# Routing of the last expert layer inside the steps of the grouped attention

## The chip, the cores and the metric

The kernel runs on one core of a Trainium2 chip. The metric is the device time of one execution in microseconds (us), as the median of three runs.

## What is computed

A two-layer transformer on 16 x 256 tokens of width 256: a linear ("lightning") attention, an expert layer with 32 experts, a grouped softmax attention with 16 query and 4 key heads, and a second expert layer with 16 experts of which each token uses two, beside a shared expert. Each sublayer sees a layer norm of x and is added to x. The change concerns the last two:

```python
def _L1_attn_ref(x, ...):
    h = _rmsnorm(x, ln_weight)
    q, k, v = h @ q_project.T + q_bias, h @ k_project.T + k_bias, h @ v_project.T + v_bias
    ...
    attn = jax.nn.softmax(scores + mask, axis=-1)
    out = jnp.einsum('bgrqk,bgkd->bgrqd', attn, v)
    ...
    return out @ o_project.T

def _L1_ffn_ref(hidden_states, gate_w, w_gate_up, w_down, shared_gate_up, shared_down):
    logits = jnp.einsum('th,eh->te', x, gate_w)
    scores = jax.nn.softmax(logits, axis=-1)
    topk_w, topk_idx = jax.lax.top_k(scores, K)
    ...
    y = jnp.einsum('eti,eih,te->th', h, w_down, combine)
    y = y + _swiglu(x @ shared_gate_up, SI) @ shared_down

x = x + _L1_attn_ref(_layernorm(x, axis=-1), ...)
x = x + _L1_ffn_ref(_layernorm(x, axis=-1), ...)
```

## The kernel before

The 4096 tokens are 32 tiles of 128 (`NT`). Five stages follow each other, each a block of its own in which every engine has its own instruction stream, written out by hand; a block ends when all engines are done.

1. `lightning_phase` and 2. `ffn_phase` make the first layer. The change leaves them alone.
3. `grouped_phase` (L1003) makes the grouped attention in 16 steps of two tiles (one sequence). A step runs over heads, s = 0 to 19, with the engines skewed: TensorE (PE) does `scores` of head s, `transpose_probs` of head s-3, `attend` of head s-4, and on even s up to 10 projects a pair of query heads; ScalarE (ACT) does `exps`, `divide_by_sum`, copies of the projections (`copy_raw`) and `copy_probsT`; VectorE (DVE) does `maximum`, `invert_sum`, the rotary products (`rotated` on odd s, `rope_sum` on even s) and `low_attn`. The output projection comes in three parts: part 0 at s = 11, parts 1 and 2 at the end. Between them stands the tail of a step: keys, two query pairs and values of the next step. Every projection goes through two PSUM banks in turn, so each fill waits until the fill two places before has been read; the order of fills is given by the numbers `F_T, F_K, F_Q, F_V, F_OUT`. The loop has 8 turns of two steps, and its last turn prepares a 17th step that never comes.
4. `routed_phase` (L1506) calls `route` (L1541), then `run_experts` (L1918), then `fetch_back` (L2080). `route` takes the result of the attention from memory again, four tiles at a time (8 steps): `statistics`, `inverse_deviation` (GpSimd, POOL), `normalise`, transposes, split of the rows in a high and a low half, `logits` (L1686), softmax, the two largest (`choose`), `ranks` on PE, `place` (slots and weights), `scatter` (POOL: one indirect DMA for each tile and choice, L1643). Beside it the expert weights are split in halves, and at its end `make_table` and `find_results` (L1840 to L1883) make the list of 80 blocks of 128 rows and where each result lies.
5. `run_experts` does the 80 blocks (load, transpose, gate and up, gating, down, store), and `fetch_back` gathers the results and adds the shared expert.

Loads are issued by SyncE (SP) through `move_x` (L67), which loads two steps ahead and once more at the end.

Of the kernel before, what the change touches and what calls it, by code (L numbers as in the profile page):

```python
# [11 lines left out]
P = 128  # L12
C = 256
# [53 lines left out]
def move_x(sp, steps, tiles, src, dst, xin, results_at, loaded, result_ready, results, stored, behind=None, beside=None):  # L67
# [24 lines left out]
    load(0, 0)  # L92
    store(steps - 1, 1)
    sp.wait_ge(stored, 16 * (steps + 1))
    sp.wait_ge(loaded[0], 16 * (steps // 2 + 1))
# [907 lines left out]
def grouped_phase(nc, banks, w, weights_loaded, weights_value, split_loaded, next_weights, src, dst):  # L1003
# [14 lines left out]
    F_T, F_K, F_Q, F_V, F_OUT = 7, 8, 10, 13, (6, 12, 15)  # L1018
    FILLS = 16
# [6 lines left out]
    with ExitStack() as ctx:  # L1026
# [7 lines left out]
        xout = sb("xout", [P, T, C])  # L1034
# [58 lines left out]

        def rotate(eng, r, d, side):
# [8 lines left out]
        @block.sync  # L1103
        def _(sp):
            move_x(sp, STEPS, T, src, dst, xin, [xout[:], xout[:]], loaded, result_ready, 1, stored, next_weights)

        @block.gpsimd
        def _(pool):
# [26 lines left out]
            with pool.Fori(0, STEPS // 2) as i:  # L1135
                for u in range(2):
                    inverse_deviation(2 * i + u + 1)

        @block.tensor
        def _(pe):  # L1140
            def bank_free(loops, f):

                if loops is None:
                    if f >= 2:
                        pe.wait_ge(*((hT_ready, 1), (raw_ready, 1), (raw_ready, 2), (raw_ready, 3), (raw_ready, 4))[f - 2])
                    return
                k = f - PROLOGUE - 2
                if k == -2:
                    pe.wait_ge(v_ready, 2 * (loops + 1))
                elif k == -1:  # L1150
                    pe.wait_ge(result_ready, loops + 1)
                elif k in F_OUT:
                    pe.wait_ge(part_added, 2 * loops + F_OUT.index(k) + 1)
                elif k < F_T:
                    pe.wait_ge(raw_ready, loops * ROPES + ROPE_PROLOGUE + k + 1)
                elif k == F_T:
                    pe.wait_ge(hT_ready, loops + 2)
                elif k < F_V:
                    pe.wait_ge(raw_ready, loops * ROPES + ROPE_PROLOGUE + k - 1)
                else:  # L1160
                    pe.wait_ge(v_ready, 2 * loops + 3 + k - F_V)

            def transpose_hn(loops, f, n):
                pe.wait_ge(hn_ready, T * (n + 1))
                bank_free(loops, f)
                out = proj_banks[f % 2][:].rearrange("p (k t) -> p k t", k=KT)
# [7 lines left out]
            def project(loops, f, wt, pair):  # L1174

                bank_free(loops, f)
                for c in range(2):
                    ch = 2 * pair + c
                    for k, a, b in products:
                        last = nc.tensor.matmul(proj_banks[f % 2][:, c * TOK:(c + 1) * TOK], wt[a][:, k, ch * HD:(ch + 1) * HD],  # L1180
# [4 lines left out]
            def project_v(loops, f, j):  # L1185
                bank_free(loops, f)
                for k, a, b in products:
                    last = nc.tensor.matmul(proj_banks[f % 2][:], hT[a][:, k, j * P:(j + 1) * P], wv[b][:, k, :],
# [34 lines left out]
            def project_out(t, part):  # L1223
                f, (first, end) = PROLOGUE + F_OUT[part], PARTS[part]
                pe.wait_ge(attn_copied, t * PAIRS + end + 2)
                bank_free(t, f)
                sums = [(hd, a, b) for hd in range(2 * first, 2 * end) for a, b in HALVES]
                for j in range(T):
                    for hd, a, b in sums:
                        at = (hd % 2) * TOK + j * P  # L1230
                        last = nc.tensor.matmul(proj_banks[f % 2][:, j * C:(j + 1) * C], attn[a][:, hd // 2 % HELD, at:at + P],  # L1231
# [20 lines left out]
            with pe.Fori(0, STEPS // 2) as i:  # L1252
                for u in range(2):
                    t = 2 * i + u
                    for s in range(HQ + 4):
                        if 3 <= s < HQ + 3:
                            transpose_probs(t * HQ + s - 3, s - 3)
                        if s < HQ:
                            if s == 0:
                                pe.wait_ge(roped, t * ROPES + ROPE_PROLOGUE - 1)  # L1260
                            elif s == 2:
                                pe.wait_ge(roped, t * ROPES + ROPE_PROLOGUE)
                            elif s % 2 == 0:
                                pe.wait_ge(roped, t * ROPES + ROPE_PROLOGUE + s // 2 - 1)
                            scores(t * HQ + s, s)
                        if s % 2 == 0 and s // 2 < PAIRS - 2:
                            project(t, PROLOGUE + s // 2, wq, 2 + s // 2)
                        if s == HQ - 4:
                            transpose_hn(t, PROLOGUE + F_T, t + 1)
                        if s == HQ:  # L1270

                            pe.wait_ge(hT_ready, t + 2)
                            project(t, PROLOGUE + F_K, wk, 0)
                        if s == HQ + 1:
                            project(t, PROLOGUE + F_K + 1, wk, 1)
                        if s == HQ + 2:
                            project(t, PROLOGUE + F_Q, wq, 0)
                        if s == HQ + 3:
                            project(t, PROLOGUE + F_Q + 1, wq, 1)
                        if s >= 4:  # L1280
                            attend(t * HQ + s - 4, t, s - 4)
                        if s == 11:
                            project_out(t, 0)
                    project_out(t, 1)
# [1215 lines left out]
```

## Time and profile before

| | |
|---|---|
| median of 3 runs | 2788.16 us (2788.1 to 2790.2) |
| the profiled execution's own time | 2792.93 us |
| its span, first to last instruction | 2791.1 us |
| PE busy | 2455.4 us, 88% |
| DVE busy | 1833.3 us, 66% |
| ACT busy | 1241.5 us, 44% |
| POOL busy | 289.9 us, 10% |
| mean granted TensorE clock | 0.938 |

The profiled execution is 4.8 us above the median. In 40 slices of 69.8 us, PE is at 9 tenths or more but for the first slice, one at the start of the grouped attention and slices 34 to 37, where it reads 7, 3, 3, 4 and the granted clock 9, 5, 5, 6. Matmuls are pipelined, so the durations of neighbours overlap and a busy PE is not PE at its peak; how long a series takes is read from start to start.

### The profile page before, as it was taken

The numbers are of one execution on the slowest core, as the hardware profiler recorded it, in microseconds if no ns is written. First come the engines' busy times: TensorE is split into PE (matmuls) and PEld (weight loads), VectorE is DVE, ScalarE is ACT, GpSimd is POOL, SyncE is SP. The second block draws the span as 40 slices with busy tenths as digits, with TensorE's granted clock in tenths as the row PEclk, the third lists the DMA queues.
The fourth block names the chain that finished last, engine by engine and source line by source line (L and its number), as shares of the span: only waits on it lengthen the run. The fifth ranks groups of instructions, "written<-read, shape, count | busy, mean of one in ns | idle before, by whom it ended". The sixth has DMA issues, their size and how long they took to land. (4 is left out here: it accounts for less than half of the span.)

```text
span 2791.1 us, 51843 instructions
## 1 busy us (share of the span) xinstructions
PE 2455.4 (88%) x17168; PEld 2176.2 (78%) x17168; DVE 1833.3 (66%) x4573; ACT 1241.5 (44%) x3422; POOL 289.9 (10%) x356
## 2 busy tenths in 40 slices
PE   6999499999999999959999999999999973349988
PEld 5777388888888888848888888888888873349977
DVE  5777666556556656557777777677777764466656
ACT  3222333333333333336676666666666651113422
POOL 3111200000000000000000000000000006520044
PEclk9999699999999999979999999999999995569999
DMA  4100804034044040040000000000000023223354
GB/s 186 37 30 23 301 1 155 23 134 155 2 155 155 1 156 16 1 189 9 9 9 9 9 9 9 9 9 9 9 10 16 9 55 123 88 79 124 124 167 150
DMA packets 91170, 193.00 MB, mean 69 GB/s; under 512 B 9548, under 2 KB 31308, under 8 KB 90060
## 3 DMA queue, kind: packets, MB, share of 16 engines
q1 hardware_dynamic: 84771, 172.92, 17.4%
q0 software_dynamic: 6144, 16.79, 1.8%
q8 instruction: 148, 2.42, 0.4%
q14 instruction: 107, 0.87, 0.1%
HBM read 72.23 MB, written 117.44 MB: 68 GB/s over the span
## 5 line engine op out<-in xcount | busy, mean ns | idle before, releaser
L357 ACT CAST f_h_high<-f_gated 128x256 fp32r<-128x256 f32 x384 | 142.6, 407 | 417.5 <-DVE f_gated L529 417.5
L512 DVE TENSOR_TENSOR f_gated<-f_silu,bank 128x512 f32<-128x512 f32 x193 | 132.7, 687 | 289.6 <-PE bank L264 247.2
L1313 ACT ACTIVATE ga_probs<-bank,ga_bias 128x128 f32<-128x128 f32 (+1 forms) x512 | 214.3, 431 | 184.7 <-DVE ga_bias L1444 182.8
L1197 PE MATMUL bank<-ga_kr,ga_q 128*128 128x128 f32 (+1 forms) x1024 | 239.7, 345 | 17.4 <-issue 12.0
L306 PE MATMUL bank<-down_low,f_h_high 128*128 128x256 f32 x768 | 219.0, 285 | 4.9 <-DVE f_h_low L535 4.9
L306 PE MATMUL bank<-f_down_high,f_h_low 128*128 128x256 f32 x768 | 216.5, 282 | 0.0
L306 PE MATMUL bank<-f_down_high,f_h_high 128*128 128x256 f32 x768 | 216.0, 281 | 0.0
L1321 ACT ACTIVATE ga_probs<-ga_probs,ga_rinv 128x128 f32<-128x128 f32 (+1 forms) x512 | 207.6, 466 | 0.0
L1098 DVE TENSOR_TENSOR ga_by_sin<-ga_raw,sin_q 64x512 f32<-64x512 f32 x260 | 178.2, 686 | 8.1
L344 ACT ACTIVATE f_silu<-bank 128x512 f32<-128x512 f32 x193 | 115.1, 596 | 138.6 <-PE bank L264 138.4
L1197 PEld LDWEIGHTS bank<-ga_kr,ga_q 128*128 128x128 f32 x1024 | 156.0, 193 | 24.4 <-issue 19.5
L1207 PE MATMUL bank<-ident,ga_probs 128*128 128x128 f32 x768 | 131.2, 280 | 42.0 <-ACT ga_probs L1321 38.0
L264 PE MATMUL bank<-f_hT_low,f_gate_high 128*128 128x512 f32 x386 | 155.6, 403 | 9.5 <-issue 4.5
L535 DVE TENSOR_TENSOR f_h_low<-f_gated,f_h_high 128x256 fp32r<-128x256 f32 x384 | 146.4, 423 | 26.2
L1231 PE MATMUL bank<-wo_low,ga_attn_high 128*128 128x256 f32 x512 | 147.8, 289 | 15.7 <-ACT ga_raw L1305 13.2
L1180 PE MATMUL bank<-ga_hT_low,ga_wq_high 128*128 128x256 f32 x520 | 158.9, 306 | 2.0 <-DVE wq_low L1412 2.0
L1219 PE MATMUL bank<-ga_probsT,ga_v 128*128 128x256 f32 x512 | 158.6, 392 | 0.0
L306 PEld LDWEIGHTS bank<-down_low,f_h_high 128*128 128x128 f32 x768 | 145.7, 190 | 14.6 <-DVE f_h_low L535 7.3
L264 PE MATMUL bank<-f_hT_high,gate_low 128*128 128x512 f32 x386 | 156.6, 406 | 0.0
L264 PE MATMUL bank<-f_hT_high,up_low 128*128 128x512 f32 x386 | 154.3, 400 | 0.0
L952 DVE TENSOR_TENSOR la_weighted<-bank,la_decay 128x384 f32<-128x384 f32 x256 | 126.0, 549 | 42.8 <-PE bank L788 42.4
L529 DVE TENSOR_TENSOR f_gated<-f_gated,f_by_unit 128x256 f32<-128x256 f32 x384 | 146.1, 422 | 11.2 <-issue 4.7
(337 smaller groups left out, 7424.2 us busy)
## 6 DMA issues: line engine op xcount, KB each, us to landing
rows_by_expert<-zeros SPq DMA_DIRECT2D x8, 9472.0 KB, 28.7
ex_xb<-rows_by_expert SPq DMA_DIRECT2D x80, 128.0 KB, 2.0
results_by_expert<-ex_y SPq DMA_DIRECT2D x80, 128.0 KB, 1.7
gu<-in_gu SPq DMA_DIRECT2D x1, 5632.0 KB, 25.8
f_xin<-x_after SPq DMA_DIRECT2D x9, 512.0 KB, 4.6
ga_xin<-x_after SPq DMA_DIRECT2D x17, 256.0 KB, 3.8
la_xin<-in_x SPq DMA_DIRECT2D x16, 256.0 KB, 2.6
x_after<-la_xout SPq DMA_DIRECT2D x16, 256.0 KB, 2.0
```

The source lines that it names most:

```text
L264: last = nc.tensor.matmul(banks_of[r][0:m], wt[a][:, k, j * P:j * P + m], hT[c][:, b, k, :], start=((k, a, c) == products[0]), stop=((k, a ...
L306: last = nc.tensor.matmul(y_banks[k // 2][:, (k % 2) * C:(k % 2 + 1) * C], h[a][0:m, r, k * P:(k + 1) * P], down[c][0:m, j, :], start=(j = ...
L357: nc.scalar.copy(h[0][0:m, r, at], gated[0:m, r, at]).then_inc(high_h_ready, 1)
L529: nc.vector.tensor_tensor(gated[0:m, r, at], gated[0:m, r, at], by_unit[0:m, u, at], ALU.mult).then_inc(whole_ready, 1)
L535: nc.vector.tensor_tensor(h[1][0:m, r, at], gated[0:m, r, at], h[0][0:m, r, at], ALU.subtract).then_inc(h_ready, 1)
L1098: return eng.tensor_tensor(by_sin[to, r], raw[frm, r], w[f"sin_{side}"][frm].unsqueeze(1).to_broadcast([half, 2, TOK]), ALU.mult)
L1180: last = nc.tensor.matmul(proj_banks[f % 2][:, c * TOK:(c + 1) * TOK], wt[a][:, k, ch * HD:(ch + 1) * HD], hT[b][:, k, :], start=((k, a, b ...
L1197: nc.tensor.matmul(s[:, c0:c0 + keys], qh[:, tile * P:(tile + 1) * P], kv[:, 0:keys], start=True, stop=False)
L1219: nc.tensor.matmul(out, v[:, 0, cols], probsT[:, hd % 2, 0:TOK], start=True, stop=False)
L1231: last = nc.tensor.matmul(proj_banks[f % 2][:, j * C:(j + 1) * C], attn[a][:, hd // 2 % HELD, at:at + P], wo[b][:, hd, :], start=((hd, a, ...
L1313: last = nc.scalar.activation(probs[:, r, c], s[:, c], ACT.Exp, bias=bias[:, r, tile:tile + 1], accum_out=rsum[:, r, tile:tile + 1])
L1321: last = nc.scalar.activation(probs[:, r, cols], probs[:, r, cols], ACT.Identity, scale=rinv[:, r, tile:tile + 1])
```

## The change

`grouped_phase` now routes the tiles of the step before inside each step. A class `Routing` holds tiles, semaphores and the parts of `route`, for two tiles at a time; the step calls them at fixed heads s. The attention's result stays in `xout` (one tile in SBUF, shared by both phases), so it isn't loaded again. Four fills of the two banks are added to a step (`rows0`, `rows1`, `logits`, `ranks`), and the order of fills becomes a list of names. The loop is 7 turns of two steps between a first step without routing and a last one (`more=False`) that no longer prepares a next. The stores of the rows (`rows_of`) move from SP to POOL. `run_experts` begins with the routing of the last two tiles and `make_table`; the splitting of the expert weights, one expert at a time, and `find_results` move into it, and `route` is gone. `make_table` gives every expert at least one block. `move_x` loads once less.

```diff
 class Routing:
+    def inverse_deviation(self, pool, n):
+        pool.wait_ge(self.var_ready, n + 1)
+        ...
+    def transposes(self, pe, n, k, bank):
+        pe.wait_ge(self.rows_ready, self.T * (n + 1))
+        for j in range(self.T):
+            last = self.nc.tensor.transpose(bank[:, j * P:(j + 1) * P], self.rows[:, j, k * P:(k + 1) * P], self.w["ident"][:])
+        ...
+    def logits(self, pe, n, bank):
+        pe.wait_ge(self.hT_ready, KT * (n + 1))
+        ...
+    def ranks(self, pe, n, bank):
+        pe.wait_ge(self.chosen_ready, n + 1)
+        ...
+    def scatter(self, pool, n, sorted_x, rows_of):
+        pool.wait_ge(self.idx_ready, n + 2)
+        for k in range(self.T):
+            for s in range(K1):
+                nc.gpsimd.indirect_dma_start(
+                    ...
+        nc.gpsimd.dma_start(rows_of[:, bass.ds(n * self.T, self.T), :], self.rows[:]).then_inc(self.rows_stored, 16)
+        pool.wait_ge(self.scattered, 16 * K1 * self.T * (n + 1))
+        pool.wait_ge(self.rows_stored, 16 * (n + 1))
 def grouped_phase(...):
-    F_T, F_K, F_Q, F_V, F_OUT = 7, 8, 10, 13, (6, 12, 15)
-    FILLS = 16
+    FILLS = ("q2", "q3", "q4", "rows0", "q5", "rows1", "q6", "logits", "q7", "out0", "T", "ranks", "k0", "k1", "q0", "q1", "out1",
+             "v0", "v1", "out2")
     def _(pool):
+                    routing.inverse_deviation(pool, t - 1)
+                    inverse_deviation(t + 1)
+                    routing.scatter(pool, t - 1, sorted_x, rows_of)
     def _(pe):
+                    if routes and s in (5, 7):
+                        route_rows(t, (s - 5) // 2)
+                    if routes and s == 9:
+                        routing.logits(pe, t - 1, bank_free(t, "logits")).then_inc(proj_ready, 1)
+                    if routes and s == 15:
+                        routing.ranks(pe, t - 1, bank_free(t, "ranks")).then_inc(proj_ready, 1)
     def _(act):
+                    if routes and s in (5, 7):
+                        routing.high(act, t - 1, (s - 5) // 2, bank)
+                    if routes and s == 11:
+                        routing.exps(act, t - 1)
     def _(dve):
+                    if routes and s == 0:
+                        routing.statistics(dve, n, xout)
                     if s % 2 == 1 and s // 2 < PAIRS - 2:
                         rotated(t, ROPE_PROLOGUE + s // 2)
+                    if routes and s == 3:
+                        routing.normalise(dve, n, xout)
+                    if routes and s in (6, 8):
+                        routing.low(dve, n, (s - 6) // 2, bank_of(t, f"rows{(s - 6) // 2}"))
+                    if routes and s == 10:
+                        routing.shift(dve, n, bank_of(t, "logits"))
+                    if routes and s == 12:
+                        routing.divide(dve, n)
+                    if routes and s == 13:
+                        routing.largest(dve)
+                    if routes and s == 14:
+                        routing.choose(dve, n)
+                    if routes and s == 16:
+                        routing.place(dve, n, bank_of(t, "ranks"))
                 ...
+                if routes:
+                    routing.number(dve, n)
                 dve.wait_ge(part_added, 2 * t + 1)
                 add_part(t, 1, xout[:]).then_inc(part_added, 1)
                 ...
+                if routes:
+                    routing.weigh(dve, n)
+            step(0, 0, 0, routes=False)
+            with dve.Fori(0, (STEPS - 2) // 2) as i:
+            ...
+            step(STEPS - 1, 1, STEPS // 2, more=False)
-def route(nc, sb, sem, ctx, banks, w, ...):
-    ...
 def run_experts(...):
     def _(sp):
+        sp.wait_ge(table_ready, 1)
+        sp.wait_ge(routing.scattered, 16 * K1 * NT)
     def _(pool):
+        routing.inverse_deviation(pool, LAST)
+        for e in range(4):
+            low_gu(e)
+        routing.scatter(pool, LAST, sorted_x, rows_of)
+        for e in range(4, E1):
+            low_gu(e)
     def _(dve):
+        ...
+        make_table()
+        routing.weigh(dve, LAST)
+        for e in range(E1 // 2):
+            low_down(e)
         low_x(0)
         low_x(1)
         for i in range(BLOCKS + 2):
+            if i < E1 // 2:
+                low_down(E1 // 2 + i)
+            if i == SHARED_AT:
+                ...
+            if i == SHARED_AT + 4:
+                find_results()
```

How the order moves, at three places. First DVE, heads 14 and 15 of a step (`ga_bias` is the maximum of a head, `ga_attn_low` the low half of an attention pair, `ro_` names the routing). Before:

```order
L1443 TENSOR_REDUCE ga_bias<-bank 128x1
L1444 TENSOR_REDUCE ga_bias<-bank 128x1
L1449 RECIPROCAL ga_rinv<-ga_rsum 128x2
L1406 REGISTER_ALU
L1407 TENSOR_TENSOR ga_attn_low<-bank,ga_attn_high 128x512
L1401 SCALAR_TENSOR_TENSOR ga_hT_low<-bank,ln_weight,ga_hT_high 128x256 x2
L1443 TENSOR_REDUCE ga_bias<-bank 128x1
L1444 TENSOR_REDUCE ga_bias<-bank 128x1
```

The same place with the change:

```order
L1701 TENSOR_TENSOR ga_attn_low<-bank,ga_attn_high 128x512
L1695 SCALAR_TENSOR_TENSOR ga_hT_low<-bank,ln_weight,ga_hT_high 128x256 x2
L61 REGISTER_ALU
L1157 MATCH_REPLACE ro_replaced<-ro_found,ro_probs 128x24 x2
L61 REGISTER_ALU
L1159 TENSOR_TENSOR ro_chosen_bf<-ro_replaced,ro_probs 128x32
L1160 TENSOR_TENSOR ro_chosen<-ro_replaced,ro_probs 128x32
L61 REGISTER_ALU
L1162 TENSOR_TENSOR ro_comb<-ro_chosen,ro_probs 128x32
L1736 TENSOR_REDUCE ga_bias<-bank 128x1
```

`choose` now stands between the low half of the next step's rows and the maximum of head 15. Second, PE around head 15 with the change (`ga_kr` are keys, `ga_probsT` the transposed probabilities):

```order
L1461 MATMUL bank<-ga_kr,ga_q 128x256
L1463 MATMUL bank<-masked,ident_bf 128x128
L1421 REGISTER_ALU
L1169 MATMUL bank<-ro_chosen_bf,earlier 128x32
L1171 MATMUL bank<-ro_chosen_bf,ones 128x16
L1174 MATMUL bank<-ro_chosen_bf,ones 128x16 x2
L1483 MATMUL bank<-ga_probsT,ga_v 128x256
L1484 MATMUL bank<-ga_probsT,ga_v 128x128
L1471 MATMUL bank<-ident,ga_probs 128x128 x3
L1444 MATMUL bank<-ga_hT_low,ga_wk_high 128x256
```

The four rank products stand before the attention of head 11, the transposes of head 13 and the key projection. Third, DVE at the start of `run_experts`, from the end of `make_table` to the first block:

```order
L2116 SCALAR_TENSOR_TENSOR table<-ex_expert,ex_begin 128x80
L2117 TENSOR_SCALAR table<-ex_expert 128x80
L1207 TENSOR_TENSOR ro_is_last<-ro_slot,ro_last_slot 128x32
L1209 TENSOR_TENSOR ro_is_last<-ro_is_last,ro_comb 128x32
L1211 TENSOR_TENSOR ro_comb<-ro_comb,ro_is_last 128x32
L1212 TENSOR_REDUCE ro_weights<-ro_is_last 128x2
L1214 TENSOR_REDUCE ro_weights<-ro_comb 128x2
L2139 TENSOR_TENSOR down_low<-down,ex_down_high 88x512 x8
L2058 TENSOR_TENSOR ex_hT_low<-bank,ex_hT_high 128x256 x2
```

The weights of the last tiles and eight halves of the down weights come between the table and the low half of the first block's rows.

## Rows read from the trace of the kernel before

**Rows 1.** Stages: stretch, length; busy us of PE, PEld, DVE, ACT, POOL; clock; DMA.

```profile
1220.00:2240.00 1020.00, 940.31 (x6776) 852.92 (x6776) 749.85 (x1692) 680.72 (x2196) 45.38 (x107) 0.99 0.04 15
2300.00:2450.00 150.00, 53.77 (x280) 49.67 (x280) 76.42 (x346) 28.74 (x30) 80.31 (x66) 0.50 0.31 106
2500.00:2650.00 150.00, 150.00 (x1128) 148.49 (x1127) 94.93 (x280) 60.38 (x212) 0.00 (x0) 1.00 0.39 125
```

**Rows 2.** Timeline where `route` begins and ends: start, duration, engine, line, idle before.

```profile
2286.32 0.35 SPq L75 DMA_DIRECT2D x_after<-ga_xout  x1
2288.74 0.81 SPq L1618 DMA_DIRECT2D ro_xin<-x_after  x2
...
2489.93 0.66 PE L1979 MATMUL bank<-gu_low,ex_hT_high 128*128 x1 [0.44 <-issue]
```

**Rows 3.** Timeline of DVE and ACT in one step of the grouped attention.

```profile
1456.17 0.75 DVE L1384 BATCH_NORM_STATS2 ga_stats<-ga_xin 128x6 f32<-128x256 f32 x2
...
1457.24 0.26 DVE L1443 TENSOR_REDUCE ga_bias<-bank 128x1 f32<-128x128 f32 x1
...
1462.38 0.29 DVE L1443 TENSOR_REDUCE ga_bias<-bank 128x1 f32<-128x128 f32 x1
...
1467.56 0.73 DVE L1395 TENSOR_SCALAR ga_hn<-ga_xin,ga_mv,ga_rstd 128x256 f32<-128x256 f32 x2
1468.21 0.28 DVE L1443 TENSOR_REDUCE ga_bias<-bank 128x1 f32<-128x128 f32 x1
...
1483.72 0.37 ACT L1313 ACTIVATE ga_probs<-bank,ga_bias 128x128 f32<-128x128 f32 x1 [0.20 <-DVE ga_bias L1444]
```

**Rows 4.** Timeline of PE in that step, and in the last step of the stage.

```profile
1459.52 0.55 PE L1207 MATMUL bank<-ident,ga_probs 128*128 128x128 f32 x3 [0.85 <-ACT ga_probs L1321]
...
1470.22 0.38 PE L1231 MATMUL bank<-wo_low,ga_attn_high 128*128 128x256 f32 x1 [0.17 <-DVE ga_attn_low L1407]
...
1483.51 0.36 PE L1180 MATMUL bank<-ga_hT_low,ga_wk_high 128*128 128x256 f32 x1
...
2279.59 0.39 PE L1188 MATMUL bank<-wv_low,ga_hT_high 128*128 128x512 f32 x1
...
2282.55 0.28 PE L1231 MATMUL bank<-wo_low,ga_attn_high 128*128 128x256 f32 x1
```

**Rows 5.** Timeline of the last two steps of `route` and of `make_table`.

```profile
2438.28 0.25 POOL L1635 TENSOR_SCALAR ro_veps<-ro_mv 128x4 f32<-128x4 f32 x1
2439.93 1.38 DVE L1765 TENSOR_SCALAR ro_rows<-ro_xin,ro_mv,ro_rstd 128x256 f32<-128x256 f32 x4 [3.79 <-DMA rows_by_expert<-ro_rows,idx]
2443.97 4.41 DVE L1888 TENSOR_TENSOR down_low<-down,down_high 88x4096 fp32r<-88x4096 f32 x1
2457.94 0.22 DVE L1780 TENSOR_TENSOR ro_shifted<-bank,ro_mx 128x64 f32<-128x64 f32 x1
2461.23 0.88 DVE L1888 TENSOR_TENSOR shared_gate_low<-shared_gate,shared_gate_high 128x704 fp32r<-128x704 f32 x1
2463.89 0.22 DVE L1811 TENSOR_TENSOR ro_slot<-bank,ro_next_slot 128x64 f32<-128x64 f32 x1
2466.40 0.17 DVE L1840 TENSOR_TENSOR ro_count<-ro_next_slot,first_slot 128x16 f32<-128x16 f32 x1
2475.80 0.20 DVE L1866 TENSOR_SCALAR table<-ro_expert 128x80 int32<-128x80 f32 x1
2479.88 0.23 DVE L1883 TENSOR_TENSOR result_at<-ro_places,ro_moved 128x64 int32<-128x64 f32 x1
```

**Rows 6.** Timeline of PE, router products of the first expert layer.

```profile
1140.78 0.26 PE L243 MATMUL bank<-f_router_high,f_hT_low 128*128 128x32 f32 x1
...
1141.90 0.26 PE L243 MATMUL bank<-f_router_high,f_hT_high 128*128 128x32 f32 x1
```

**Rows 7.** Groups by line: busy us, mean ns; idle before and its releasers.

```profile
L1643 POOL DMA_INDIRECT rows_by_expert<-ro_rows,idx x64 | 63.8, 997 | 76.3 <-DVE idx L1823 59.3 <-issue 15.5 <-DVE ro_mv L1756 1.5
```

**Rows 8.** Waits, 1400 to 2200 us (12 steps): us in total, times, longest.

```profile
PEld bank L1188 <- DVE ga_xout L1417: 4.2, 12, 0.4
```

More of the change, by code:

```diff
@@ L1174, in project @@
             def project(loops, f, wt, pair):
[L1176 removed]
+                bank = bank_free(loops, f)
                 for c in range(2):
@@ L1223, in project_out @@
             def project_out(t, part):
-                f, (first, end) = PROLOGUE + F_OUT[part], PARTS[part]
+                first, end = PARTS[part]
                 pe.wait_ge(attn_copied, t * PAIRS + end + 2)
-                bank_free(t, f)
+                bank = bank_free(t, f"out{part}")
                 sums = [(hd, a, b) for hd in range(2 * first, 2 * end) for a, b in HALVES]
@@ L1251, in _ @@
             pe.wait_ge(split_ready, 4)
-            with pe.Fori(0, STEPS // 2) as i:
-                for u in range(2):
[L1254 to L1284, printed above, removed]
-                    project_v(t, PROLOGUE + F_V, 0)
-                    project_v(t, PROLOGUE + F_V + 1, 1)
-                    project_out(t, 2)
@@ L1375, in _ @@
+                    step(2 * i + u + 1)
+            step(STEPS - 1, more=False)
         @block.vector
@@ L1919, in run_experts @@
+def run_experts(nc, sb, sem, ctx, banks, w, routing, xout, down_loaded, shared_loaded, names, shared_high, table, result_at,
+                sorted_x, sorted_y, rows_of, load_rest):
     RING, LAG = 4, 8
     D = HALF1
+    LAST = NT // routing.T - 1
+    SHARED_AT = E1 + 8
+    gu = sb("gu_high", [P, E1, KT, GU1], F32R), w["gu_low"]
+    down = sb("down_high", [P, E1, 2, C], F32R), w["down_low"]
+    scratch = sb("scratch", [P, NT * K1 * E1])
+    count, count_blocks, ends, shorter = (sb(name, [P, E1]) for name in ("count", "count_blocks", "ends", "shorter"))
+    expert, begin = sb("expert", [P, BLOCKS]), sb("begin", [P, BLOCKS])
+    moved = sb("moved", [P, NT * K1])
@@ L1999, in project_down @@
             last.then_inc(down_ready, 1)
+        for k in range(KT):
+            routing.transposes(pe, LAST, k, banks[k]).then_inc(rows_turned, 1)
+        routing.logits(pe, LAST, banks[2]).then_inc(logits_ready, 1)
+        routing.ranks(pe, LAST, banks[3]).then_inc(ranks_ready, 1)
         transpose_x(0)
         transpose_x(1)
+        pe.wait_ge(table_ready, 1)
         experts = {}
@@ L2031, in copy_h, with high_gu, high_down @@
             nc.scalar.copy(h[0][0:D, b % 2], h_banks[b % 2][0:D, 0:2 * P].rearrange("p (s t) -> p s t", s=2)).then_inc(high_h_ready, 1)
+        def high_gu(e):
+            nc.scalar.copy(gu[0][:, e], w["gu"][:, e]).then_inc(gu_high_ready, 1)
+        def high_down(e):
+            nc.scalar.copy(down[0][0:D, e], w["down"][0:D, e]).then_inc(down_high_ready, 1)
+        for e in range(4):
+            high_gu(e)
+        for k in range(KT):
+            act.wait_ge(rows_turned, k + 1)
+            routing.high(act, LAST, k, banks[k])
+        for e in range(4, 8):
+            high_gu(e)
+        routing.exps(act, LAST)
+        for e in range(8, E1):
+            high_gu(e)
+        act.wait_ge(down_loaded, 16)
+        for e in range(E1 // 2):
+            high_down(e)
         copy_x(0)
@@ new lines, in low_down @@
+        def low_down(e):
+            dve.wait_ge(down_high_ready, e + 1)
+            nc.vector.tensor_tensor(down[1][0:D, e], w["down"][0:D, e], down[0][0:D, e], ALU.subtract).then_inc(down_split, 1)
+        routing.statistics(dve, LAST, xout)
+        routing.normalise(dve, LAST, xout)
+        for k in range(KT):
+            routing.low(dve, LAST, k, banks[k])
+        dve.wait_ge(logits_ready, 1)
+        routing.shift(dve, LAST, banks[2])
+        routing.divide(dve, LAST)
+        routing.largest(dve)
@@ L2067, in _ @@
+        routing.choose(dve, LAST)
+        dve.wait_ge(ranks_ready, 1)
+        routing.place(dve, LAST, banks[3])
+        routing.number(dve, LAST)
+        make_table()
+        routing.weigh(dve, LAST)
+        for e in range(E1 // 2):
+            low_down(e)
         low_x(0)
```

954 lines of the change are left out of this document (474 added, 480 removed).

## The prediction

> **What bounds the kernel now.** I read the stages first. In the grouped attention PE is busy 940.31 of 1020 us at a granted clock of 0.99, DVE 749.85 and ACT 680.72: all three have little air [rows 1]. In `route` none has a load: of 150 us PE is busy 53.77, DVE 76.42, ACT 28.74, at a clock of 0.50, that is PE at 1.2 instead of 2.4 GHz [rows 1]. That stage is a chain of latencies. In the experts PE is dense (150.00 of 150) and DVE has slack, 94.93 [rows 1]. Then the boundaries: `route` runs from SP's first load at 2288.74 to the first block's product at 2489.93, 201.2 us [rows 2]. So the question is what the same routing costs when it lies between instructions of a loop that is nearly full, and how much of the 201.2 is left. For the first I read the timeline of one step, engine by engine. On DVE and ACT it is a closed loop: a head's maximum frees its exps, its probabilities free PE's transposes. Where it closes can be seen at PE, which waits 0.85 us for ACT's probabilities at 1459.52 and 0.17 for DVE's low half at 1470.22, and at ACT, which waits 0.20 for a maximum at 1483.72 [rows 3, 4]. So which engine ends a step changes inside the step: work on DVE counts in some heads and is hidden in others.
>
> **Part 1: `route` goes, -172 us.** What is left of the 201.2 is the routing of the last two tiles as one chain, from the same start: statistics 1.07 (1456.17 to 1457.24 [rows 3]); POOL's root 1.65 (2438.28 to 2439.93 [rows 5]); normalise 0.65 (1467.56 to 1468.21 [rows 3]); four transposes with both halves 1.8, an estimate from such instructions of 0.3 to 0.5; 12 products of the router 2.7, as 11 such starts took 1.12 over 10 intervals at full clock (0.112 each, 1140.78 to 1141.90 [rows 6]) and the clock here is half [rows 1]; softmax and choice 2.8, less than the 3.29 that four tiles took (2457.94 to 2461.23 [rows 5]); ranks 0.5; place up to the indices 1.5, of 2.51 with the weights (2463.89 to 2466.40 [rows 5]); `make_table` 10.5, as it took 9.6 (2466.40 to 2475.80 and its 0.20 [rows 5]) and gets five small instructions more; weigh 1.0; eight `low_down` 4.4, half of the sixteen experts' split, which was 4.41 for 4096 columns at a time, 8 experts (2443.97 [rows 5]); `low_x` 0.4. Sum 29.0, so 201.2 - 29.0 = 172. Hidden in it: the last four scatters, at 997 ns each on POOL plus issue, 1.3 us [rows 7], some 8 us with their landing, beside the 10.5 of `make_table`; the gate halves on POOL, likewise. If the down weights' load or their high halves aren't ready when `low_down` comes, 4 to 12 us of this come back; no row shows that load, 0 is taken because it can be issued at the start of the chain.
>
> **Part 2: no 17th preparation, -8.** The last step no longer projects values and keys for a step that never comes. There 12 products of 512 columns stood from 2279.59 to 2282.55, 2.96 us [rows 4], twice the width of the 48 smaller ones (5.9); with the transposes about 9, of which I take 8, since part lay under DVE. Bounds -3 (values alone) and -9.
>
> **Part 3: routing inside 15 steps, +67.** Per step, by place:
> - *Normalise at s = 3*, on DVE. From maximum to maximum the pair of heads took 5.14 without such an instruction (1457.24 to 1462.38) and 5.83 with it (1462.38 to 1468.21), +0.69 [rows 3]. Now the odd pair gets one too: +0.67.
> - *PE*: 4 transposes 0.45 and 12 products 1.34 by the pitch of [rows 6], and the ranks. Of this the transposes' first half lies before PE's wait of 0.85 [rows 4] and is absorbed; PE is dense from 1459.52 to 1470.22, where what is added counts: +1.55.
> - *Divide at s = 12*: three small DVE instructions before a maximum, +0.5 (estimate from DVE's 0.2 to 0.3 [rows 3, 5]).
> - *Choose at s = 14*: five small instructions, about 1.2 us, ahead of the maximum of head 15, for which ACT waited 0.20 already at 1483.72 [rows 3]; PE's key projections stand behind at 1483.51 [rows 4]. +1.0.
> - *Number in the tail*: before the sum that frees the bank of the last value projection, for which PE waited 4.2 us in 12 steps, 0.35 each [rows 8]. There is no slack, so +0.75.
>
> That is 4.5 for 14 steps, and 3.7 for the last, whose tail is gone: +67. At nothing: the statistics at s = 0 and weigh (DVE idles there; without that cover 1.07 and 1.0); low halves, shift and largest (DVE waits for PE in those heads; without cover 0.7 to 1 each); ACT's two high halves and one exps (idle by a third [rows 1]). POOL: the scatter waits on POOL for its landing, and behind it stands only the next step's root; four scatters, landing and the rows' store end well before it. POOL's whole scatter was 63.8 us of work [rows 7], 4 per step. SP loses the stores of rows and one load, and nothing waits longer for it.
> Bounds of a step: below 2.2 (PE's 16 x 0.112 and ranks 0.45, DVE all hidden), above 7.6 (every DVE instruction counts: 1.07 + 0.65 + 0.7 low halves + 2.8 + 2.4); that is +33 to +114.
>
> By the Trainium skill ("Perfetto Trace Analysis", Identifying the Most-Contended Engine) the engine of the highest occupancy is the one to judge by, with matmul busy time a poor measure of PE's headroom. By its first half PE's work alone would count, +33 in place of +67; DVE's place in the chain speaks against it, and no run so far shows the added work itself.
>
> **Part 4: splits inside the experts, +6.** 70 blocks took 150 us (280 instructions on DVE, four to a block), 2.14 each, with DVE busy 1.36 [rows 1]. A `low_down` of 0.55 in each of the first eight blocks fits: about 0.5 in all. The halves of the shared weights come as one burst at block 24, 2.6 us (2461.23 to 2463.89 [rows 5]), and `find_results` at 28, 4.1 (2475.80 to 2479.88 [rows 5]); each is longer than the 0.8 of slack in a block, and what rows are in store ahead takes off about one: 1.6 + 3.1, and 1 for a later catch-up. Bounds 0 (all absorbed by the buffers) and 9.
>
> **Sum.** -172 - 8 + 67 + 6 = -107. Against the profiled execution's 2792.9 that is 2686; this one lies 4.8 above the median of 2788.2, and from the median it is 2681. I give 2682.
>
> **Rivals.**
> - *PE alone counts* (2.2 a step): DVE is busy only 0.735 of the time [rows 1], so its instructions might all fall in gaps. Against it: ACT waits for maxima and PE for DVE's sums at two of the places of change [rows 3, 8]. -172 - 8 + 33 + 6 = -141: 2647. Chance 0.15. It is what the Trainium skill's rule above would give.
> - *DVE counts in full* (7.6 a step): the loop through maximum and exps is closed in every head, so nothing on DVE is free. For it: the pair with a normalise was longer by its whole length [rows 3]. Against it: DVE idles by a quarter. +114: 2728. Chance 0.17.
> - *Slower*: the routing's chain ends up in line on PE's queue. PE does its work in order, and now logits wait for both engines' halves, and ranks for the choice. If these come late, PE stands at the wait with attention and keys queued behind it, and everything else follows. Were the whole chain of one part (1.65 + 0.65 + 1.8 + 1.3 + 2.8 + 0.5 + 1.5 + 2.9 for the rest, 13.1 us) to stand so in each of 15 steps, it would be 197: +23, 2811. The change is slower from (172 + 8 - 6) / 15 = 11.6 us a step. Against it: several heads lie between each part and what waits for it. Chance 0.03.
> - *The change doesn't do what it says at the experts' start*: the tail of `route` stays, because `low_down` waits for the down weights and DVE does splits in place of blocks: 12 us more, 2694, inside the range. Chance 0.04.
>
> **How the numbers follow.** The forecast has 0.61; it, the fourth rival and most of the first two lie in 2645 to 2725. The lower end holds the PE-alone case, the upper nearly the DVE one; bounds of parts 1, 2 and 4 (+12, +5, +3) are smaller than that. About 0.2 is left out, half of it above. A measurement of this kernel can tell 0.2%, 5.6 us, from no change. Only the third rival is slower, so faster 0.96; the same takes a step of 11.3 to 12 us, 0.01; slower 0.03.
>
> **What would show it.** In the changed profile: no stage at a clock of 0.50 longer than some 30 us before the first block's product, and that product within 33 us of the experts' start (part 1); the last step shorter than the others by the tail (part 2); a step longer by 4.5 us, with growth at the heads 3, 8 to 12, 14 and in the tail, ACT's wait for the maximum of head 15 near 1.2 and PE's wait for the sum before the last fill near 1.1 (part 3; growth of 2.2 at PE alone or 7.6 spread over all heads would be the first two rivals); stalls of 1 to 3 us at blocks 24 and 28 and none in the first eight (part 4). The prediction is wrong if POOL's landing wait makes a step wait for its root, if PE idles before logits or ranks by more than 0.3 us, or if the first block starts 45 us or more after the stage's start.

## The result

The changed kernel takes 2699.11 us (median of four runs, 2691.88 to 2701.94), the kernel before 2788.13 beside it: a ratio of 0.9676, with a 95% interval of 0.9654 to 0.9697. That is 89 us less, where 106 were forecast; it lies inside the range. The profiled execution has a span of 2700.3 us against 2791.1, so 90.8 us have to be found. The span is divided into stretches: an `x_after` store ends each step of the attention, the first gate product is PE's first product of the first block of the experts, and the load of `fb_hn` begins the fetching back. These boundaries in the timeline of the changed kernel (start, duration, engine, line):

```profile
1307.85 0.36 SPq L75 DMA_DIRECT2D x_after<-x_attended  x1
...
2285.72 0.35 SPq L75 DMA_DIRECT2D x_after<-x_attended  x1
...
2344.78 0.34 SPq L75 DMA_DIRECT2D x_after<-x_attended  x1
2350.77 0.39 SPq L2504 DMA_DIRECT2D down<-in_down  x1
...
2393.60 0.65 PE L1958 MATMUL bank<-gu_low,ex_hT_high 128*128 x1 [11.79 <-DVE ex_hT_low L2058]
...
2576.17 0.34 SPq L2218 DMA_DIRECT2D fb_hn<-normalised_rows  x1
```

The same places of the kernel before, beside those of [rows 2], and at the end of its `route` POOL's last scatter and SP's first load of the experts:

```profile
1311.07 0.36 SPq L75 DMA_DIRECT2D x_after<-ga_xout  x1
...
2222.34 0.35 SPq L75 DMA_DIRECT2D x_after<-ga_xout  x1
...
2475.90 0.96 POOL L1643 DMA_INDIRECT rows_by_expert<-ro_rows,idx  x1 [0.30 <-issue]
...
2485.08 5.16 SPq L1955 DMA_DIRECT2D ex_xb<-rows_by_expert  x5
...
2666.10 0.33 SPq L2120 DMA_DIRECT2D fb_hn<-normalised_rows  x1
```

| stretch | before | after | difference | forecast |
|---|---|---|---|---|
| start to the store of step 0 | 1311.07 | 1307.85 | -3.2 | 0 |
| steps 1 to 14 of the attention | 911.27 | 977.87 | +66.6 | +63 |
| last step | 63.98 | 59.06 | -4.9 | -4.3 |
| last store to the first gate product | 203.61 | 48.82 | -154.8 | -172 |
| blocks of the experts | 176.17 | 182.57 | +6.4 | +6 |
| fetching back | 125.0 | 124.1 | -0.9 | 0 |

One row is far off: the start of the experts, by 17 us, as much as the forecast is off in all. The others are off by up to 4 us and nearly cancel. (The first row is not the change: in kernels with the same first stages the first load of the attention came anywhere from 1189.0 to 1204.4 us.) The stages, against [rows 1]:

```profile
1220.00:2240.00 1020.00, 912.06 (x6609) 827.30 (x6610) 783.52 (x2096) 643.73 (x2098) 117.86 (x198) 0.98 0.07 23
2351.00:2393.00 42.00, 5.50 (x24) 4.11 (x24) 34.40 (x64) 18.51 (x31) 27.59 (x19) 0.50 0.53 133
```

In the attention PE falls from 940 to 912 of 1020 us busy and DVE rises from 750 to 784: the steps got longer faster than PE got work. In the 42 us before the first block DVE is busy 34.4 of them, and the timeline of DVE and POOL there shows with what:

```profile
2350.80 0.75 DVE L1076 BATCH_NORM_STATS2 ro_stats<-x_attended 128x6 f32<-128x256 f32 x2 [6.05 <-PEq L1258]
...
2353.18 6.64 POOL L1931 TENSOR_TENSOR gu_low<-gu,ex_gu_high 128x704 fp32r<-128x704 f32 x4
2353.35 3.32 DVE L1095 TENSOR_SCALAR ro_rows<-x_attended,ro_mv,ro_rstd 128x256 f32<-128x256 f32 x2 [1.39 <-POOL ro_rstd L1089]
...
2376.59 0.20 DVE L2117 TENSOR_SCALAR table<-ex_expert 128x80 int32<-128x80 f32 x1
...
2377.93 15.20 DVE L2139 TENSOR_TENSOR down_low<-down,ex_down_high 88x512 fp32r<-88x512 f32 x8
2378.07 18.70 POOL L1931 TENSOR_TENSOR gu_low<-gu,ex_gu_high 128x704 fp32r<-128x704 f32 x9 [5.04 <-issue]
```

Eight halves take 15.20 us, for which [rows 5] had 4.41 with nothing on POOL beside it, and two rows are normalised in 3.32, for which [rows 3] had 0.73. Both times POOL is at its own subtractions. And the stage itself begins 5.99 us after the last store, where [rows 2] show 2.42 for the stage that followed the attention before.

Inside a step the growth can be read head by head, at ACT's first exponential of a head, as a distance from the store before. The changed kernel, heads 4, 11, 13 and 15 between two stores:

```profile
1515.73 0.35 SPq L75 DMA_DIRECT2D x_after<-x_attended  x1
...
1527.19 0.37 ACT L1598 ACTIVATE ga_probs<-bank,ga_bias 128x128 f32<-128x128 f32 x1 [1.25 <-DVE ga_bias L1737]
...
1547.10 0.37 ACT L1598 ACTIVATE ga_probs<-bank,ga_bias 128x128 f32<-128x128 f32 x1
...
1556.14 0.37 ACT L1598 ACTIVATE ga_probs<-bank,ga_bias 128x128 f32<-128x128 f32 x1 [0.21 <-DVE ga_bias L1737]
...
1561.52 0.37 ACT L1598 ACTIVATE ga_probs<-bank,ga_bias 128x128 f32<-128x128 f32 x1 [1.07 <-DVE ga_bias L1737]
...
1583.85 0.35 SPq L75 DMA_DIRECT2D x_after<-x_attended  x1
```

The kernel before, the same heads (head 15 is in [rows 3]):

```profile
1440.80 0.35 SPq L75 DMA_DIRECT2D x_after<-ga_xout  x1
...
1451.65 0.37 ACT L1313 ACTIVATE ga_probs<-bank,ga_bias 128x128 f32<-128x128 f32 x1 [0.60 <-DVE ga_bias L1444]
...
1471.43 0.40 ACT L1313 ACTIVATE ga_probs<-bank,ga_bias 128x128 f32<-128x128 f32 x1
...
1479.17 0.40 ACT L1313 ACTIVATE ga_probs<-bank,ga_bias 128x128 f32<-128x128 f32 x1
...
1504.81 0.35 SPq L75 DMA_DIRECT2D x_after<-ga_xout  x1
```

Head 4 lies 11.46 us behind the store instead of 10.85, head 11 31.37 instead of 30.63, head 13 40.41 instead of 38.37, head 15 45.79 instead of 42.92, the next store 68.12 instead of 64.01. So the step grows by 0.6 at the normalise, by 0.1 up to head 11 (the statistics, the transposes and the low halves are hidden), by 1.3 with logits and divide, by 0.8 with the choice of the two largest, and by 1.2 in the tail: 4.1. What PE waits for in that step (us, times, longest) names the added waits: ahead of the ranks, of the second pair of transposes of the rows, of the second value projection and of the key projection:

```profile
PE bank L1169 <- DVE ro_chosen_bf L1159: 1.6, 1, 1.6
PE bank L1101 <- DVE ro_hT_low L1109: 0.9, 1, 0.9
PE bank L1452 <- DVE x_attended L1710: 0.8, 1, 0.8
PE bank L1444 <- DVE ro_next_slot L1187: 0.6, 1, 0.6
```

The second of them lies before head 11 and adds next to nothing there.

Every second step is longer. A turn of the loop is the place where its body of two steps begins again; at the six turns a step takes 71.7 to 73.2 us instead of 68.1 (before 65.7 to 67.6 instead of 64.0). There PE stands idle for no wait that the profile shows (`<-issue`), and then runs at a granted clock of 0.50, 1.2 instead of 2.4 GHz. The turn at 1585 in the changed kernel, PE's first product behind it:

```profile
1585.00 0.48 PE L1461 MATMUL bank<-ga_kr,ga_q 128*128 128x128 f32 x2 [2.06 <-issue]
```

And the stretch that follows (columns as in [rows 1]):

```profile
1586.50:1589.50 3.00, 3.00 (x14) 2.69 (x14) 1.15 (x5) 1.75 (x6) 0.94 (x2) 0.50 0.06 16
```

So it goes at all six turns of this execution, and once where PE waits for the choice before the ranks; in the kernel before at one turn of seven.

### The profile page after: what moved, and what is told of

It reads as the page before. It is cut to its first block and busy times, and to the rows that moved or that the text cites. A ratio compares the mean times of both kernels' runs of the same rounds, so it can differ in the third digit from the quotient of the medians.

```text
span 2700.3 us, 52473 instructions
## 1 busy us (share of the span) xinstructions
PE 2421.6 (90%) x17104; PEld 2144.9 (79%) x17104; DVE 1854.8 (69%) x4774; ACT 1235.4 (46%) x3455; POOL 309.4 (11%) x393
## 5 line engine op out<-in xcount | busy, mean ns | idle before, releaser
L265 PE MATMUL bank<-f_hT_high,f_gate_high 128*128 128x512 f32 x386 | 153.4, 397 | 0.0
```

The lines of the kernel that those rows point to most:

```text
L265: last = nc.tensor.matmul(banks_of[r][0:m], wt[a][:, k, j * P:j * P + m], hT[c][:, b, k, :], start=((k, a, c) == products[0]), stop=((k, a ...
```

## The experiments

The theory after the result: (a) the start of the experts is 17 us longer than forecast because DVE's subtractions wait for POOL's (13.5 us) and because POOL's DMAs hold up the change of stage (3.6); (b) the cost of a routing instruction in a step is set by its place; (c) a turn of the loop costs more than before, as the clock falls behind it. The rivals: for (a), the halves are slow in themselves; for (b), a DVE instruction counts in full wherever it stands; for (c), the longer code. Ratios are to the kernel before, on the same chip.

| kernel | median us | ratio | 95% interval |
|---|---|---|---|
| the changed kernel again | 2697.70 | 0.9675 | 0.9654 to 0.9696 |
| POOL's later halves wait | 2685.16 | 0.9636 | 0.9623 to 0.9649 |
| POOL's first halves wait | 2696.65 | 0.9669 | 0.9653 to 0.9685 |
| choice ahead of the low halves | 2679.16 | 0.9620 | 0.9603 to 0.9638 |
| PE's steps written out | 2688.57 | 0.9649 | 0.9636 to 0.9662 |
| all steps written out | 2680.25 | 0.9612 | 0.9596 to 0.9628 |
| bursts spread | 2695.71 | 0.9666 | 0.9646 to 0.9686 |
| the five edits together | 2642.97 | 0.9481 | 0.9465 to 0.9496 |
| the same again | 2646.88 | 0.9489 | 0.9475 to 0.9503 |
| and numbers at head 16 | 2634.49 | 0.9449 | 0.9435 to 0.9463 |

### The changed kernel again

> The changed kernel once more, as the measure for the runs beside it. The four times so far lie between 2691.9 and 2701.9 us. If the spread comes from the turns of the loop over the steps (after six turns PE stood 1.8 to 2.5 us and the clock then fell to 0.50 for about 3 us), the profile of this run shows five to six such places again, each step there 3.5 us longer than the one before it (71.6 instead of 68.1). If it is something in the experts, the steps are alike and the blocks differ.

The steps off the turns are 68.0 to 68.2 again, those at the turns 70.0 to 72.3; the clock fell behind three of the six, and behind one wait for the choice. PE stood 2.39 us at one turn and 1.74 at the last, in the timeline:

```profile
1722.90 0.48 PE L1461 MATMUL bank<-ga_kr,ga_q 128*128 128x128 f32 x2 [2.39 <-issue]
...
2140.75 0.48 PE L1461 MATMUL bank<-ga_kr,ga_q 128*128 128x128 f32 x2 [1.74 <-issue]
```

Behind the first the clock stayed:

```profile
1724.50:1727.50 3.00, 3.00 (x25) 2.69 (x24) 2.23 (x9) 2.26 (x9) 0.94 (x2) 1.00 0.00 0
```

Behind the other, the shorter one, it fell to 0.50 (2141.3 to 2144.7). So the length of the standstill alone doesn't decide it; what does stays open. At a turn the step is PE's standstill (1.6 to 2.5 us in the two profiles) and 0.3 us longer than a plain one, and 1.5 us more where the clock falls behind it; a fall behind the choice adds some 0.6. The experts' start is the same, 48.84 us.

### POOL's halves out of DVE's way

```diff
         routing.scatter(pool, LAST, sorted_x, rows_of)
+        pool.wait_ge(down_split, E1 // 2)
         for e in range(4, E1):
             low_gu(e)
```

> POOL's low halves of the gate weights from the fifth expert on wait until DVE has done the first eight halves of the down weights; nothing else changes. Theory (DVE and POOL slow each other when both subtract tiles in SBUF): the eight halves take 4.4 us as in the kernel before, in place of 15.2, and the first gate product comes 38 us after the last store of the attention in place of 48.8; 8 to 11 us faster in all, since the second eight now meet POOL in the first blocks and may cost up to 3. Rival (the halves are slow in themselves in pieces of one expert, or wait for the casts of ACT): 15 us again, total within 2 us.

```profile
2336.16 0.34 SPq L75 DMA_DIRECT2D x_after<-x_attended  x1
...
2369.32 4.90 DVE L2140 TENSOR_TENSOR down_low<-down,ex_down_high 88x512 fp32r<-88x512 f32 x8
...
2374.70 0.66 PE L1959 MATMUL bank<-gu_low,ex_hT_high 128*128 x1 [1.42 <-DVE ex_hT_low L2059]
```

The eight halves take 4.90 us in this kernel's timeline, and the first gate product comes 38.54 after the last store in place of 48.8, as the theory said; the blocks take 181.6, so nothing of it comes back. The whole is 12.5 us faster than the changed kernel beside it, a little more than the 8 to 11 expected; the stretch shows 10.3 of them. The rival is out.

```diff
         routing.inverse_deviation(pool, LAST)
+        pool.wait_ge(routing.rows_ready, routing.T * (LAST + 1))
         for e in range(4):
             low_gu(e)
```

> At the experts' start POOL's first four low halves of the gate weights wait until DVE has normalised the last rows; nothing else changes. Theory (DVE's 3.32 us for two rows that take 0.7 in the steps is POOL's subtraction beside it): the normalise takes 0.7, the first gate product comes 46.2 us after the last store in place of 48.8, 2 to 3 us in all. Rival (the normalise is slow because it is the first to read the sum in SBUF after the stage's change): 3.3 again.

```profile
2352.17 0.73 DVE L1095 TENSOR_SCALAR ro_rows<-x_attended,ro_mv,ro_rstd 128x256 f32<-128x256 f32 x2 [1.40 <-POOL ro_rstd L1089]
```

0.73 us for the two rows, in place of 3.32, and 45.3 to the first product. Of the 3.5 us that this is earlier, 2.0 lie ahead of the eight halves, and 1.5 are the halves, which took 13.72 here, as POOL's later ones began only 1.1 us behind them. In the total 3 us can't be told from the spread; the stretch shows them.

### The choice ahead of the low halves

```diff
+                    if routes and s == 14:
+                        routing.choose(dve, n)
                     if s >= 6 and s % 2 == 0:
                         low_attn(t, (s - 6) // 2)
                     ...
-                    if routes and s == 14:
-                        routing.choose(dve, n)
```

> On DVE, the choice of the two largest at head 14 stands ahead of the low half of the attention pair and of the next step's rows, in place of behind them; nothing else changes. Theory (what counts of a routing instruction is set by its place: here DVE stood 1.25 us before the low half, waiting for ACT): PE's wait of 1.6 us before the ranks goes to under 0.4, the maximum of head 15 comes 0.8 us earlier, a step is 0.8 to 1.6 us shorter, 12 to 24 us in all. Rival (every DVE instruction counts wherever it stands, as in the second rival of the prediction): the step keeps its length, within 3 us in all.

A step of this kernel from store to store, with head 15:

```profile
1370.75 0.36 SPq L75 DMA_DIRECT2D x_after<-x_attended  x1
...
1415.72 0.37 ACT L1598 ACTIVATE ga_probs<-bank,ga_bias 128x128 f32<-128x128 f32 x1 [0.20 <-DVE ga_bias L1737]
...
1438.03 0.35 SPq L75 DMA_DIRECT2D x_after<-x_attended  x1
```

Head 15 lies at 44.97, 0.82 earlier, and the step is 67.28, 0.84 shorter: the choice is hidden, its forecast price of 1.0 was its place. PE's wait of 1.6 before the ranks is gone, yet only half of it shows in the step; the wait for the next slots, behind it, grew from 0.6 to 1.2. The clock fell at one turn and nowhere else, which fits a total that gained 18.5 us, where 15 steps of 0.84 make 12.6.

### The steps written out

```diff
-            with pe.Fori(0, (STEPS - 2) // 2) as i:
-                for u in range(2):
-                    step(2 * i + u + 1)
+            for t in range(1, STEPS - 1):
+                step(t)
```

> PE's stream of the steps is written out, 14 steps instead of 7 turns of two; the other engines keep their loop. Theory (a turn of PE's loop costs the 1.8 to 2.5 us that PE stands for no wait, and the half clock behind it another 1.4): all steps take 68.1 us, 6 x 3.5 = 21 us less in all. Rival (the turn is set by the other engines' loops, or the longer stream is fetched with stalls of its own): steps at the turn stay above 70 us, or all steps grow; the total within 5 us.

The steps at a turn fall to 69.7 to 70.5, not to 68.1, and the clock falls behind one of the six only, and at two waits for the choice; the whole gained 9 us of the 21 expected. The remainder is DVE's own turn: ahead of the first maximum of a step it stands for no wait that the profile shows at five of the six turns (2.3 to 2.4 us), at the second as follows:

```profile
1576.99 0.29 DVE L1735 TENSOR_REDUCE ga_bias<-bank 128x1 f32<-128x128 f32 x1 [2.32 <-issue]
```

Each side was half right, and the next run wrote out the loops of ACT, DVE and POOL in the same way.

> The 14 steps are written out on PE, ACT, DVE and POOL, so that none of them has a turn. With PE alone written out the steps at a turn took 69.8 us, as DVE then stood 2.54 us at its own turn. Theory (each engine stands some 2 us at its turn, side by side): all 14 steps at 68.1 us, 10 us less than with PE alone, 15 to 20 less than the changed kernel. Rival (straight code of this length is fetched too slowly): single steps of 70 us at places that are no turns, total as with PE alone or slower.

Now the 14 steps take 67.8 to 68.6; 2680.25, 17 us less than the changed kernel (15 to 20 expected), so longer code isn't slower here. A turn so costs some 2 us on PE and on DVE, side by side, and the fall of the clock behind it, where it comes, 1.5 more. The steps of 68.5 hold a fall each, four in all, at the one long wait of PE that is left, the one for the choice; one of them, the wait in the timeline:

```profile
1767.84 0.19 PE L1169 MATMUL bank<-ro_chosen_bf,earlier 128*128 128x32 bf16 x1 [1.62 <-DVE ro_chosen_bf L1159]
```

And the stretch that begins with its end:

```profile
1767.50:1770.50 3.00, 2.67 (x14) 2.52 (x15) 1.25 (x7) 1.88 (x8) 0.00 (x0) 0.53 0.00 0
```

### Bursts in the blocks

```diff
-            if i == SHARED_AT:
-                for k, (name, high) in enumerate(zip(names, shared_high)):
-                    ...
-            if i == SHARED_AT + 4:
-                find_results()
+            if i in (SHARED_AT, SHARED_AT + 4, SHARED_AT + 8):
+                ...
+            if i in (SHARED_AT + 12, SHARED_AT + 16, SHARED_AT + 20, SHARED_AT + 24):
+                find_results((i - SHARED_AT) // 4 - 3)
```

> In the experts, DVE's halves of the shared weights come one each at blocks 24, 28 and 32, and the four pieces of find_results at 36, 40, 44 and 48, in place of one burst at 24 and one at 28; nothing else changes. Theory (a burst costs what exceeds the 0.8 us that DVE has left in a block): from the first gate product to the end of the blocks 176.5 us in place of 182, 5 to 6 us in all. Rival (DVE has nothing left in a block, so that the work counts in full wherever it stands): 182 again, within 1 us.

ACT's gating of two blocks that follow each other, in the changed kernel at `find_results`:

```profile
2459.54 0.32 ACT L2011 ACTIVATE ex_silu<-bank 128x176 f32<-128x176 f32 x1 [1.33 <-PE bank L1958]
2465.33 0.32 ACT L2011 ACTIVATE ex_silu<-bank 128x176 f32<-128x176 f32 x1 [3.14 <-PE bank L1958]
```

And with the work spread:

```profile
2455.33 0.32 ACT L2011 ACTIVATE ex_silu<-bank 128x176 f32<-128x176 f32 x1 [1.32 <-PE bank L1958]
2457.46 0.32 ACT L2011 ACTIVATE ex_silu<-bank 128x176 f32<-128x176 f32 x1 [1.28 <-PE bank L1958]
```

5.79 us against 2.13. (In the second profile of the changed kernel this burst is milder, 5.06.) The blocks take 177.8 in place of 181.3 to 182.6, a little less gain than the 5 to 6 expected: the four blocks from 24 on still lose 0.6 (9.14 us against 8.52). ACT's three casts remain a burst there, which was not tried apart. The total, 2695.71, doesn't show the gain: it lies within the spread of the changed kernel's runs, and in this profile the eight halves beside POOL took 16.55 us, so that the first product came 1.4 us later.

### All of it together

> All of it together: both waits of POOL at the experts' start, the choice ahead of the low halves, the steps written out on four engines, the work at blocks 24 and 28 spread. If the parts lie in different stretches they add up: 10.3 (eight halves) + 2.7 (normalise) + 12.6 (choice, 15 steps of 0.84) + 15 to 20 (turns) + 5.5 (bursts) = 46 to 51 us less than the changed kernel, about 2650. If the choice and the turns share a gain (the run with the choice had one drop of the clock after a turn, the changed kernel three and six), some 5 less.

2642.97, 55 us below the changed kernel's 2697.7 and 5.2% below the kernel before. The stretches add up: steps of 67.05, 36.2 from the last store to the first product, blocks of 178.6. It came out some 4 us beyond what was expected at best; the same kernel measured again below, 2646.88, lies at that edge. In this profile, as in those of the next two runs, the clock falls nowhere in the 14 steps, whose stretch in the first of them reads:

```profile
1304.00:2260.00 956.00, 885.51 (x6554) 805.09 (x6553) 762.84 (x2096) 631.51 (x2079) 126.76 (x198) 1.00 0.06 21
```

### Numbers at head 16, and the gap between the stages

```diff
                         routing.place(dve, n, bank_of(t, "ranks"))
+                        routing.number(dve, n)
                 ...
-                if routes:
-                    routing.number(dve, n)
```

> The kernel with all five edits, and the numbers of the slots moved on DVE from the tail to right behind the places at head 16, in every step. First question, the gap of 6.0 us between the last store of the attention and the first instruction of the experts, 2.4 in the kernel before. Theory (the stage ends some 8.4 us after POOL's last DMA issue, as the stage of the routing did before): the last step's scatter starts 1.7 us earlier, since DVE stood 1.2 us there for ACT, and the gap falls to about 4.3. Rival (PE's stream, or the store, sets it): the gap stays at 6.0 within 0.3. Second question, the term of 0.75 us a step for the numbers ahead of the sum of part 1: if that place costs, PE's wait before the second value projection falls from 0.8 to 0.35 and a step is up to 0.7 us shorter, 10 us in all; if DVE is full from head 16 to the end of a step, so that the place is indifferent, the step's length stays within 0.2. Total 2630 to 2643.

> The kernel with the five edits once more, as the measure for the run beside it: 2642 to 2644 us, steps of 67.05, gap of 6.0.

The five edits alone took 2646.88 us this time, some 3 above what was expected, and the steps of 67.05 and the gap of 6.0 came again. The end of the attention in the kernel with the numbers at head 16, POOL's last DMA, SP's last store and DVE's first instruction of the experts:

```profile
2290.05 0.60 POOL L1227 DMA_DIRECT2D normalised_rows<-ro_rows  x1
...
2294.96 0.34 SPq L75 DMA_DIRECT2D x_after<-x_attended  x1
...
2299.14 0.75 DVE L1076 BATCH_NORM_STATS2 ro_stats<-x_attended 128x6 f32<-128x256 f32 x2 [4.21 <-PEq L1258]
```

With the five edits alone, in the profile of the section before:

```profile
2298.17 0.60 POOL L1227 DMA_DIRECT2D normalised_rows<-ro_rows  x1
...
2301.21 0.34 SPq L75 DMA_DIRECT2D x_after<-x_attended  x1
...
2307.25 0.75 DVE L1076 BATCH_NORM_STATS2 ro_stats<-x_attended 128x6 f32<-128x256 f32 x2 [6.07 <-PEq L1258]
```

The gap from the store falls from 6.0 to 4.2, as the theory said, while the distance from POOL's last DMA to the next stage is 9.1 in both. So it is in the changed kernel (its last one starts at 2341.73, the stage at 2350.80), and at the end of `route` before (2475.90 to 2485.08, 9.2). The store doesn't set this change of stage, nor does PE; POOL's last DMA does. (Whether by its start or by its landing, for which POOL waits there, no run tells: the landing follows the start by 2.4 us each time.) And the step falls from 67.05 to 66.48 us, since PE's wait before the second value projection is gone: the numbers' place in the tail cost 0.57.

## Why the prediction came out as it did

- **Part 1 (-172 forecast, -154.8 measured) failed in size.** Of the chain's 29.0 us, all but two terms came nearly as said: without the eight halves and the normalise 23.95 were forecast and 24.3 measured (42.8 from 2350.80 to 2393.60, less 15.20 and 3.32). The mis-sized terms are `low_down`, 4.4 against 15.2, and the normalise, 0.65 against 3.32. The step that failed is the sentence that the gate halves on POOL are hidden. Hidden from the path they were, but not from DVE: taking them out of its way gave 4.90 and 0.73. Two signs named ahead failed with it: the first product came 42.8 us after the stage's start, where 33 was named, and the clock stood at 0.50 for 46 us ahead of it, where some 30 were named. The Trainium skill (SBUF — State Buffer, SBUF: two separate sides) states that a DVE operation with two inputs in SBUF and a GpSimd operation that reads SBUF exclude each other for the whole instruction; the trace agrees, 1.90 us on average for one half beside POOL's 2.08 for one of its own, 0.61 without. Whether the same holds the normalise up, which reads one tile and two columns of scalars, no run tells; that POOL's subtractions do it is shown. The rest, 3.6 us, is the start: the same distance from the last store was assumed, and POOL's scatter, which the change brings into that stage, moved it from 2.4 to 6.0.
- **Part 2 (-8) was right**, with the tail's 0.75: the last step is 9.1 us shorter than a plain step ahead of it, 59.06 against 68.1, where 8.75 were forecast.
- **Part 3 (4.5 a step) was right in its mechanism and near in size**, 4.1 away from the turns. Normalise 0.6 (0.67 forecast), logits and divide 1.4 (2.05), choice 0.8 (1.0), tail 1.2 (0.75, and PE's wait for the sum 0.8 where near 1.1 was named); hidden were the statistics, the low halves and the transposes, as said. ACT's wait at head 15 is 1.07, where near 1.2 was forecast. What was missing is the turn: 6 turns of 4.0 us more than a plain step against 7 of 2.2 before, +9, most of it the clock, which the prediction left out. With 14 times 4.1 that makes about the 66.6 (63 forecast); that the stretch lies so near is in part luck, since plain steps 0.4 us shorter than forecast and turns that were not thought of pull in opposite ways. One sign named as speaking against the prediction did appear, PE's wait of 1.6 before the ranks; moving the choice took 0.84 off a step.
- **Part 4 (+6) was right**: 6.4. The four blocks from 24 took 1.5 us more than four times 2.13, those from 28 4.6 more (3.1 in the second profile); forecast were 1.6, and 3.1 with 1 of catching up.
- **The rivals.** PE alone (2.2 a step) and DVE in full (7.6) are both out at 4.1; that an engine's place in the chain decides is shown by the choice and the numbers, which took 0.84 and 0.57 off a step by moving. The chain in line on PE would have cost 13.1 a step. The Trainium skill's rule of the highest occupancy (Perfetto Trace Analysis, Identifying the Most-Contended Engine), read as the prediction read it, that PE's added work alone counts, would have given 2.2 a step; 4.1 was measured.

## What to carry to other kernels

Work that moves beside other work has two prices, its own and what it takes from its neighbours: before calling it hidden, look at what the other engines do at that very time, POOL beside DVE above all. In a loop that is nearly full, put small work where its engine already waits for another; moving five instructions by two places gave 0.8 us a step, moving seven forward by some nine us gave 0.6. Where a stage's end looks longer than its last instruction, look for the last DMA that POOL issued.

## What the runs showed of the hardware

- DVE and POOL subtracting tiles in SBUF at once: eight DVE instructions in 15.20 us (13.7 to 16.7 in the other profiles that leave POOL's halves beside them) in place of 4.90, two rows normalised in 3.32 in place of 0.73.
- A stage that ended with DMAs issued by POOL gave way to the next 9.1 to 9.2 us after the start of the last one: in all eleven profiles with the change, and at the end of `route` before.
- A turn of a loop with bodies of this length: PE stands 1.4 to 2.6 us, DVE 2.3 to 2.5 where PE has no turn. Behind it, and behind PE's wait of 1.6 us for the choice, the clock falls to half for some 3.4 us at some times and not at others (at turns one of seven before, six and three of six in two profiles of the changed kernel; four of 14 waits with the steps written out). With both places gone it fell in none of the 14 steps of three profiles. Why at one turn and not at another was not found.
